# A decoder block on one core: seven warm-up products at the start, and half of x2 transposed by VectorE and moved by transfers

### What is the reference?

```python
def _L0_cond_ref(x, weights, condition):
    W = weights[condition]
    return jnp.einsum('bct,bcd->bdt', x, W)
...
    q = rms_norm(hidden_states @ Wq + bq, gq)
    k = rms_norm(hidden_states @ Wk + bk, gk)
    v = hidden_states @ Wv + bv
    attn = jax.nn.softmax(jnp.einsum('bhqd,bhkd->bhqk', q, k) * scale, axis=-1)
    out = jnp.einsum('bhqk,bhkd->bhqd', attn, v)
    return out @ Wo + bo
...
    # u: (batch, 32 channels, 512); K: one kernel of 512 for each channel
    y = jnp.fft.irfft(uf * kf[None], n=n)[..., :Lq]
    y = y + u * D[:, None]
    return y * mask[:, None, :]
...
    base_out = jnp.matmul(x, kernel) + bias
    Ax = jnp.einsum('bri,bti->btr', A_eff, x_flat)
    delta_flat = jnp.einsum('bor,btr->bto', B_eff, Ax)
...
    x = x + attention(cond(x))
    x = x + ffn(cond2(x))
```

### What was edited?

At the start, TensorE does seven warm-up products in place of five ahead of the one-hot product. ScalarE and VectorE handle the first two mixed tiles before they split the first weights, and VectorE makes the whole copies (mix_f) later in its order.

At the end, the groups of x are placed so that even groups are the half that unit 6 completes. In unit 6, after each group is accumulated, VectorE transposes it in blocks of 32x32 into x2_turn; ScalarE then issues 16 transfers from x2_turn into x2p. The odd groups still go through TensorE and ScalarE; the last of them is accumulated, transposed and copied in two halves. x2p has a new layout, in which the copy writes whole rows and the convolution's stationary operand is read at a stride of 32 elements. The load of ffn_raw stands later in SyncE's order, the transposes of the low-rank sums (a_turn, b_turn) come in unit 6 and no longer in unit 7, and two warm-up products in place of five stand ahead of the convolution.

```diff
@@ -46,6 +46,7 @@
 O_BANK = (0, 1, 6, 7)
 OUT_BANK = (6, 7, 4, 5)
 GROUP_ORDER = (3, 0, 1, 2)
+GROUP_AT = (0, 2, 4, 6, 1, 3, 5, 7)
 UNITS = ((3, 1), (3, 0), (0, 0), (0, 1), (1, 0), (1, 1), (2, 0), (2, 1))
 HG = G // 2
 NCOND, NLORA, RANK = 16, 16, 32
@@ -148,12 +149,13 @@
             [("mix_f", [P, KC, TOK], F32)],
             [("wv_raw", [P, 4, 2, 512], F32)],
             [("p_blocks", [P, OCT, HG, P], F32)],
-            [("x2p", [P, SEQ, KC, BATCH], F32)])
-
-        (las_nat, las_t, lbs_nat, lbs_t, kzero), (sm_s, turns, prod), (y_tok, o_stage) = overlay(
+            [("x2p", [P, KC, G, BPG, SEQ], F32)])
+
+        (las_nat, las_t, lbs_nat, lbs_t, kzero), (sm_s, turns, prod), (x2_turn,), (y_tok, o_stage) = overlay(
             [("las_nat", [P, KC, 32], F32), ("las_t", [P, KC, RANK], F32),
              ("lbs_nat", [P, KC, RANK], F32), ("lbs_t", [P, KC, 32], F32), ("kzero", [32, P], F32)],
             [("sm_s", [P, OCT, HG, 32], F32), ("turns", [P, 16, 32], F32), ("prod", [P, 16, 32], F32)],
+            [("x2_turn", [P, KC, KC, HG, SEQ], F32)],
             [("y_tok", [P, 2, FEAT], F32), ("o_stage", [P, 2, FEAT], F32)])
         u_tab = prod
         k_sb = turns[:, 0:8, :]
...
@@ -312,7 +315,7 @@
         @block.sync
         def _(sp):
             def load_x(n):
-                sp.dma_start(x_nat[:, 2 * n:2 * n + 2, :], x_rows[:, 2 * n:2 * n + 2, :]).then_inc(x_in[n], 16)
+                sp.dma_start(x_nat[:, 2 * n:2 * n + 2, :], x_rows[:, GROUP_AT[2 * n]:GROUP_AT[2 * n] + 3:2, :]).then_inc(x_in[n], 16)
             for n in range(2):
                 sp.dma_start(cond_nat[NCOND * n:NCOND * n + NCOND], cond_w.rearrange("n c d -> n (c d)")).then_inc(cond_in, 16)
...
@@ -446,14 +449,14 @@
             load_unit(6)
             next_weights(5)
             load_unit(7)
-            sp.wait_ge(pv_mm, OCT * 8)
-            sp.dma_start(ffn_raw[:], ffn_w.rearrange("(c p) n -> p c n", p=P)).then_inc(ffn_in, 16)
             sp.wait_ge(turned, 2)
             sp.wait_ge(soft, 6 * 7 + 1)
             sp.dma_start(toep0[:], bass.AP(kpad.tensor, 0, [[1, P], [PADL, 16], [1, 512]])).then_inc(toep_in0, 16)
             for c in range(KC):
                 for q in range(4):
                     sp.dma_start(a_scr[quadrant(q), c, :, RANK:], a_turn[quadrant(c), :, q, :]).then_inc(lora_out, 16)
+            sp.wait_ge(pv_mm, OCT * 8)
+            sp.dma_start(ffn_raw[:], ffn_w.rearrange("(c p) n -> p c n", p=P)).then_inc(ffn_in, 16)
             for q in range(4):
                 sp.dma_start(b_scr.rearrange("r g (c q o) -> q r (g c) o", q=4, o=32)[q],
                              b_turn[quadrant(q)].rearrange("r g c o -> r (g c) o")).then_inc(lora_out, 16)
...
@@ -817,7 +823,7 @@
                     mm(bank(to, P), tile, tile, start=True, stop=True)
             pe.wait_ge(const_ok, 1)
-            spin(5, ones[:, :], 7)
+            spin(7, ones[:, :], 7)
             pe.wait_ge(cond_in, 48)
             pe.wait_ge(hot_ok, 1)
             pe.wait_ge(fill_ok, 2)
...
@@ -1110,28 +1116,31 @@
                     if n == 0 and g == 1:
                         kern()
-            def transpose_x2(g):
-
-                pe.wait_ge(acc_ok, HG * 6 + g + 1)
-                if g >= 4:
-                    pe.wait_ge(x2p_ok, g - 3)
-                for c in range(KC):
-                    last = nc.tensor.transpose(bank(PV_BANK[g % 4])[:, P * c:P * c + P], acc[:, g, P * c:P * c + P], ident[:, :])
+            def transpose_x2(g, part=range(KC), to=None):
+
+
+                for c in part:
+                    last = nc.tensor.transpose(bank(PV_BANK[g % 4] if to is None else to)[:, P * c:P * c + P], acc[:, g, P * c:P * c + P], ident[:, :])
                 last.then_inc(xt_mm, 1)
             attend(7)
             project_first(7)
             pe.wait_ge(alo_ok, OCT * 8)
-            for g in range(4):
-                transpose_x2(g)
             project_second(7, 0)
             project_second(7, 1)
+            pe.wait_ge(acc_ok, HG * 7 + 1)
             transpose_x2(4)
             project_second(7, 2)
+            pe.wait_ge(acc_ok, HG * 7 + 2)
             transpose_x2(5)
             project_second(7, 3)
+            pe.wait_ge(acc_ok, HG * 7 + 3)
             transpose_x2(6)
-            transpose_x2(7)
+            pe.wait_ge(acc_ok, HG * 7 + 4)
+            transpose_x2(7, range(0, 2))
+            pe.wait_ge(acc_ok, HG * 7 + 5)
+            pe.wait_ge(x2p_ok, 1)
+            transpose_x2(7, range(2, 4), PV_BANK[0])
             def convolve(u):
@@ -1146,7 +1155,7 @@
                 for c in range(KC):
                     for q in range(BPG):
                         ch = 4 * u + q
-                        last = mm(bank(2 + u % 2)[quadrant(q), P * c:FEAT], x2p[:, ch, c, :],
+                        last = mm(bank(2 + u % 2)[quadrant(q), P * c:FEAT], x2p[:, c, :, :, ch].rearrange("p g b -> p (g b)"),
                                   backwards(toep[:, ch % 16, P * c:FEAT]), start=(c == 0), stop=(c == KC - 1),
                                   tile_position=(0, 32 * q))
                 last.then_inc(conv_mm, 1)
@@ -1162,8 +1171,9 @@
                                                ident[:, :])
                 last.then_inc(turn_mm, 1)
-            spin(5, ident[:, :], 7)
-            pe.wait_ge(x2p_ok, G)
+            spin(2, ident[:, :], 7)
+            pe.wait_ge(x2_moved, 16 * BPG * KC)
+            pe.wait_ge(x2p_ok, HG + 1)
             convolve(0)
             for u in range(1, 8):
                 convolve(u)
@@ -1255,10 +1265,12 @@
                     sc.activation(mix_f[:, :, tok], src, ACT.Copy)
                 sc.activation(mix_hi[:, :, tok], src, ACT.Copy).then_inc(mixhi_ok, 1)
+            for n in range(2):
+                mix_out(n)
             act.wait_ge(w_in[0], 32)
             sc.activation(w_hi[0][:, 0:4, :].rearrange("p b n -> p (b n)"),
                           w_raw[0][:, 0:4, :].rearrange("p b n -> p (b n)"), ACT.Copy).then_inc(whi0_ok, 1)
-            for n in range(G):
+            for n in range(2, G):
                 mix_out(n)
             act.wait_ge(prm_mm, 1)
             sc.activation(params[:].rearrange("p n h -> p (n h)"), bank(1, 288), ACT.Copy).then_inc(prm_ok, 1)
@@ -1478,14 +1490,22 @@
                     exp_scores(n + 2)
-            def x2_out(g):
-
-                act.wait_ge(xt_mm, g + 1)
-                sc.activation(x2p[:, :, :, BPG * g:BPG * g + BPG].rearrange("p s c b -> p c b s"),
-                              bank(PV_BANK[g % 4]).rearrange("p (c b s) -> p c b s", c=KC, b=BPG), ACT.Copy).then_inc(x2p_ok, 1)
-
-            for g in range(G):
-                x2_out(g)
+            act.wait_ge(x2_turned, HG)
+            for b in range(BPG):
+                for k in range(KC):
+                    act.dma_start(x2p[quadrant(k)].rearrange("p c (g e) b s -> p e b (c g) s", e=2)[:, 0, b],
+                                  x2_turn[quadrant(b), k].rearrange("p c g s -> p (c g) s")).then_inc(x2_moved, 16)
+
+            def x2_out(n, g, part=slice(0, KC), at=None):
+
+                act.wait_ge(xt_mm, n)
+                sc.activation(x2p[:, part, GROUP_AT[g], :, :],
+                              bank(PV_BANK[g % 4] if at is None else at).rearrange("p (c b s) -> p c b s", c=KC, b=BPG)[:, part], ACT.Copy).then_inc(x2p_ok, 1)
+
+            for n in range(1, 4):
+                x2_out(n, n + 3)
+            x2_out(4, 7, slice(0, 2))
+            x2_out(5, 7, slice(2, 4), PV_BANK[0])
             act.wait_ge(ffn_in, 16)
             sc.activation(ffn_hi[:].rearrange("p c n -> p (c n)"), ffn_raw[:].rearrange("p c n -> p (c n)"),
                           ACT.Copy).then_inc(fhi_ok, 1)
@@ -1562,15 +1582,26 @@
                 src = bank(2 + n % 6).rearrange("p (c t) -> p c t", c=KC)
                 dve.wait_ge(mixhi_ok, n + 1)
                 v.tensor_tensor(mix_lo[:, :, tok], src, mix_hi[:, :, tok].bitcast(F32), ALU.subtract).then_inc(mixlo_ok, 1)
-                if n not in MIXF_ACT:
-                    v.tensor_copy(mix_f[:, :, tok], src).then_inc(mixf_ok, 1)
-
+
+            def mix_whole(n):
+
+                tok = slice(P * MIX_ORDER[n], P * MIX_ORDER[n] + P)
+                v.tensor_copy(mix_f[:, :, tok], bank(2 + n % 6).rearrange("p (c t) -> p c t", c=KC)).then_inc(mixf_ok, 1)
+
+            mix_out(0)
+            mix_whole(0)
+            mix_out(1)
             dve.wait_ge(whi0_ok, 1)
             v.tensor_tensor(w_lo[0][:, 0:4, :].rearrange("p b n -> p (b n)"),
                             w_raw[0][:, 0:4, :].rearrange("p b n -> p (b n)"),
                             w_hi[0][:, 0:4, :].rearrange("p b n -> p (b n)").bitcast(F32), ALU.subtract).then_inc(wlo_ok, 1)
-            for n in range(G):
+            for n in range(2, 6):
                 mix_out(n)
+            mix_whole(2)
+            mix_whole(4)
+            mix_out(6)
+            mix_whole(6)
+            mix_out(7)
```

(47 more changed lines are left out.)

### What does the profiler show before the change?

One profiled execution on the slowest core, in us unless ns is written; L12 is line 12 of the kernel. 1 busy time (PEld: TensorE's weight loads), 2 busy tenths in 40 slices (PEclk: granted clock), 3 DMA queues, 4 the chain that ended last, 5 costly groups with the idle time before them and its releaser, 6 DMA issues.

```text
span 803.7 us, 15196 instructions
## 1 busy us (share of the span) xinstructions
PE 795.6 (99%) x6093; PEld 651.7 (81%) x6093; DVE 643.1 (80%) x646; ACT 332.2 (41%) x374; POOL 520.5 (65%) x451
## 2 busy tenths in 40 slices
PE   9999999999999999999999999999999999999998
PEld 7777888888888888888888888888888888888466
DVE  7799888888888888987889769989899888861442
ACT  4655555555555555572222226322422331322520
POOL 4999887333333333428998995979999999910420
PEclk9999999999999999999999999999999999999999
DMA  7031111111111111304434421456404813418502
GB/s 207 28 85 50 52 52 52 53 52 52 52 52 52 52 52 42 115 2 157 182 139 180 180 105 55 169 79 187 157 1 157 316 61 147 157 50 257 127 18 88
DMA packets 80735, 81.87 MB, mean 102 GB/s; under 512 B 26044, under 2 KB 61212, under 8 KB 78652
## 3 DMA queue, kind: packets, MB, share of 16 engines
q1 hardware_dynamic: 80188, 81.24, 31.2%
q10 hardware_dynamic: 512, 0.13, 0.1%
HBM read 64.97 MB, written 16.40 MB: 101 GB/s over the span
## 4 chain that ended last, share of the span: by engine, by line
PE 91%; DVE 3%; POOL 3%; ACT 2%; DMA 1%; issue 1%; SPq 0%; DVEq 0%; POOLq 0%
PE psum L862 13%; PE psum L864 12%; PE psum L863 12%; PE psum L808 7%; PE psum L810 7%; PE psum L809 7%; PE psum L1061 7%; PE psum L1090 4%; PE psum L1092 4%; PE psum L1091 4%; PE psum L1078 3%; PE psum L1080 3%; PE psum L1079 3%; PE psum L901 3%; PE psum L1149 1%; DMA w_raw<-in_wk 1%
## 5 line engine op out<-in xcount | busy, mean ns | idle before, releaser
L506 POOL TENSOR_TENSOR w_raw<-w_raw 128x256 f32<-128x256 f32 x31 | 45.1, 1454 | 123.1 <-DMA w_raw<-in_wk 122.6
L862 PE MATMUL psum<-t_hi,w_hi 128*128 128x512 f32 x248 | 100.5, 405 | 0.0
L864 PE MATMUL psum<-t_hi,w_lo 128*128 128x512 f32 x248 | 96.5, 389 | 0.0
L863 PE MATMUL psum<-t_lo,w_hi 128*128 128x512 f32 x248 | 96.5, 389 | 0.0
L1370 ACT ACTIVATE sq<-qk_sb 128x1024 f32<-128x1024 f32 x31 | 32.9, 1063 | 140.7 <-issue 127.5
L1637 DVE TENSOR_TENSOR sumsq<-sumsq,sq 128x1024 f32<-128x1024 f32 x62 | 80.2, 1295 | 0.0
L1409 ACT ACTIVATE at_hi<-psum,params 128x512 fp32r<-128x512 f32 x64 | 44.0, 688 | 69.6 <-PE psum L1061 69.6
L862 PE MATMUL psum<-mix_hi,w_hi 128*128 128x512 f32 x186 | 72.5, 390 | 0.2 <-DVE w_lo L1541 0.2
L863 PE MATMUL psum<-mix_lo,w_hi 128*128 128x512 f32 x186 | 72.4, 389 | 0.0
L864 PE MATMUL psum<-mix_hi,w_lo 128*128 128x512 f32 x186 | 72.4, 389 | 0.0
L1541 DVE TENSOR_TENSOR w_lo<-w_raw,w_hi 128x1792 fp32r<-128x1792 f32 x30 | 61.4, 2047 | 1.5 <-ACT w_hi L1246 1.5
(11 more groups left out here) (287 smaller groups left out, 2130.2 us busy)
## 6 DMA issues: line engine op xcount, KB each, us to landing
v_sb<-v_scr_dram SPq DMA_DIRECT2D x6, 2048.0 KB, 7.9
v_scr_dram<-v_sb SPq DMA_DIRECT2D x9, 1024.0 KB, 3.9
w_raw<-in_wq SPq DMA_DIRECT2D x32, 256.0 KB, 2.9
w_raw<-in_wk SPq DMA_DIRECT2D x32, 256.0 KB, 3.2
wv_raw<-in_wv SPq DMA_DIRECT2D x16, 512.0 KB, 4.4
toep<-kpad_dram SPq DMA_DIRECT2D x2, 4096.0 KB, 14.5
wo_raw_a<-in_wo SPq DMA_DIRECT2D x4, 1024.0 KB, 5.2
wo_raw_b<-in_wo SPq DMA_DIRECT2D x4, 1024.0 KB, 5.2
```

The source lines that it names most:

```text
L862: mm(bank(n), wh, hi[:, c, tok], start=(i == 0), stop=False)
L863: mm(bank(n), wh, lo[:, c, tok], start=False, stop=False)
L864: last = mm(bank(n), wl, hi[:, c, tok], start=False, stop=(i == 1))
```

### How fast was the old version?

| | before |
|---|---|
| time, median of 3 runs | 806.79 us (804.92 to 807.19) |
| the profiled execution | 805.49 us, span 803.7 us |
| TensorE products busy | 795.6 us, 99% of the span |
| VectorE busy | 643.1 us, 80% |
| ScalarE busy | 332.2 us, 41% |
| GpSimd busy | 520.5 us, 65% |
| chain that ended last | 91% on TensorE |

### What was predicted before the run?

TensorE, busy 99% of the span, was taken to bound the kernel, so gains count only where it waits or runs at half pace. 806.8 - 1.3 (opening) - 2.3 (end) = 803.2 us, range 801.0 to 807.0.

### Faster or slower?

New time over old: 0.996, so close to no change.

| | before | after |
|---|---|---|
| median | 806.17 us (804.92 to 807.44, 7 runs) | 803.22 us (802.58 to 805.62, 7 runs) |
| ratio to before | | 0.996 (95%: 0.9947 to 0.9972) |
| the profiled execution | 805.49 us, span 803.7 | 805.62 us, span 803.5 |

The account below looks back on a forecast made before the run.

Parts of the forecast that it names:

- the opening: Kernel start: no gap before the one-hot product, mostly full pace, and the GpSimd chain moving as well; gain 1.3 us.
- the end: Before the convolution: transposes off TensorE and shorter last copies; convolution starts near 744.0 instead of 746.33, gain 2.3 us.
- The transposes: End: sixteen transposes of the first half of x2 leave TensorE's path, at some 0.11 us each, 1.8 us.
- the last copies: End: the last two copies out of PSUM, halved and contiguous, should end some 0.6 us sooner after the last projection.
- The transfers: End: 16 transfers issued by ScalarE from about 720, 1.0 us each; last lands near 741, 3 us to spare.
- The slower way that was named: End: 2 us per issue, last landing near 755, convolution 8 us late, about 813 us; slower by over 0.3%: chance 0.11.
- the one-hot product would take near 2 us: Opening: with seven warm-ups and no gap, the product runs mostly at full pace, near 2 us instead of 3.75.
- the mix product start near 7.7 us: Opening: with seven warm-ups, the mix product starts near 7.7 us instead of 9.02.
- the 0.3 us that was said: Opening: with seven warm-ups, the one-hot product starts about 0.3 us later.
- the chain through GpSimd moves as well: Opening: VectorE's 1.22 us weight split goes behind the first mixed tile, so GpSimd's chain moves and the gain reaches the end.

### Why was the prediction right in the sum, and where a step failed?

The prediction was 803.2 us, as 806.8 less 1.3 for the opening and 2.3 for the end; the median is 803.22. That the two meet so closely is luck. The forecast was a saving of 3.6 us and the measured one is 2.95, 806.17 less 803.22, since the kernel before, 806.79 us in its first three runs, has a median of 806.17 over seven. And one step of the opening failed.

**Main cause.** The larger and surer part is the end, where ScalarE's last copies and sixteen transposes delayed the convolution. From the last addition of the sixth unit to the first product of the convolution it took 34.22 us before and 31.66 in each of the three profiles that have the new end: 2.56 us. With the end alone the kernel took 804.71 us where before took 806.26, 0.9979 of it (0.9970 to 0.9988), so 1.6 to 1.7 us are left of the 2.56 in the time.

**The end: 2.3 us was predicted, 2.56 measured in that stretch, and about 0.8 is paid back elsewhere.** The transposes were put at 1.8 us and the last copies at 0.6, which is 2.4, entered as 2.3. With the transposes on TensorE again and the rest of the change kept, the stretch took 33.38 us: 1.72 us is the transposes, and 0.84 the halved and contiguous copies together with the shorter warm-up ahead of the convolution, which the prediction did not name. Before the change and after it, the copies and the warm-up end within 0.02 us of each other (746.27 and 746.29, 745.78 and 745.80), so by these rows neither alone would have given it all; they were not run apart.

Left out were two prices. One is that of the new layout: the convolution's weight loads, at a stride of 128 bytes, take 163 ns and not 109, its rounds are 2.94 us apart and not 2.88, and from its start to the last output it takes 54.41 to 54.90 us in four profiles with the new layout (mean 54.56) and 54.04 to 54.18 in four with the old one (mean 54.10): 0.46 us, about eight rounds at 0.06. The rounds are as slow without any transfer, so it is the stride. The Trainium skill, page SBUF — State Buffer, section "Door 1: The DMA port swizzle", says that SBUF has 16-byte lines and that each access which crosses to a new one pays a penalty; by that rule every element of such a load pays, and the trace agrees as far as the loads are longer.

The other price lies outside the span: an execution's time exceeds its span by 2.1 to 2.2 us in the kernels with the 16 transfers and by 1.7 to 1.9 in all others, also with the transfers and VectorE's transposes of x2 taken out and the rest of the change kept. That is some 0.35 us; what takes it is open. So 2.56 - 0.46 - 0.35 leaves about 1.75 us by the rows, and the time of the end alone says 1.6 to 1.7.

**The transfers did not hold up the convolution, as predicted.** It was said that issuing sixteen takes about 16 us and that the last lands some 3 us early. They took 15.50 and 13.81 us to issue in the two profiles of the change, and the last landed at least 1.3 us before the convolution in the first and 3.3 in the second. The slower way that was named, 2 us for each issue and a time of 813 us, did not come about.

**The opening: 1.3 us was predicted, and this step failed in two places.** First, it was said that without a gap ahead of it the one-hot product would take near 2 us and the mix product start near 7.7 us. In the profiles with seven warm-up products the product took 3.34, 3.00, 2.76, 2.33 and 2.09 us, and the mix product started at 8.63, 8.30, 8.12, 7.70 and 7.59; with five it took 3.75 in all three profiles, behind a gap of about 0.6 us. Nor did the longer warm-up delay the product by the 0.3 us that was said: it started at 4.14 to 4.28 us in place of 4.12. No gap was left in any of the five with seven. The granted clock reads 1.0 in all, so it is the records that tell the pace: four at half pace, as at 1.2 GHz, take the 3.75 (0.94 us each, where the mix product takes 0.116 for a quarter of the columns), and the shorter lengths mean that the switch to the pace of 2.4 GHz falls at a different point in each execution. The prediction took the best case for the usual one: a mean of 8.07 us for the mix product, so 0.95 us gained and not 1.3. The Trainium skill, page TensorE: Matmul & The Clock Gate, section "Part 1: The HAM clock gate", says that it is "run-variable", and that the same kernel shows 6, 11 or 14 slow products depending on the phase at its start; the five lengths here agree with that.

Second, it was said that the chain through GpSimd moves as well, since the 1.22 us split of the first weights leaves its front. It does leave it, but it then runs beside GpSimd's third sum: the split takes 1.80 us and the sum 1.60 in place of 0.74, in all five profiles of the new order and in none of the three of the old. From GpSimd's first sum to VectorE's split of the third head's weights it takes 24.2 us in the old order and 24.9 to 25.0 in the new, so about 0.75 us goes back into the chain. Up to the third head's split it is 27.8 us from the landing of the first weights in the old order (27.83, 27.82, 27.82) and 28.3 us from the start of the mix product in the new (28.27 to 28.31 in five profiles). The Trainium skill, page GPSIMD Engine Reference, section "1. Specifications", has GpSimd share its SBUF interfaces with VectorE, with contention when a VectorE instruction has two SBUF inputs; both of these subtract one SBUF operand from another, and the trace agrees: 0.74 us for the sum alone, 1.60 beside the split.

These two distances explain why the halves of the opening win little by themselves. Warm-up alone moved the mix product by 1.43 us and the third head's split by 0.22, as much as the weights happened to land earlier; the order alone put that split at 37.26 us, 0.5 us later than before. Together they bring it to 36.90, 36.61, 36.41 and 36.00 us, a mean of 36.48, against 36.88 for the three profiles in the old order (36.76, 37.35, 36.54): 0.4 us, not 1.3.

**What stays open.** The times give the opening more than these rows do: alone 0.9989 of before (0.9975 to 1.0003), about 0.9 us, and 1.7 us on top of the new end (804.71 against 802.97). Also with TensorE doing all transposes the kernel took 2.1 us off (804.13 against 806.26), of which the rows of its end explain about 0.4. The rows of the opening account for 0.4 on average, with a spread of 0.9 between single executions. From the third head's split to the sixth unit, where the code is the same in all, single executions took 674.30 to 677.31 us, and one profile of a kernel is too little to say whether the opening changes anything there. So it is shown that the end is worth about 1.75 us by its rows and 1.0 to 2.4 by time; the opening's share is some 0.4 to 1.7 us and not settled more closely, and that the prediction's 1.3 lies inside is no proof of its step.

### What carries over to other kernels?

Before counting a saving on the busiest engine, follow the second chain that ends at the same point: here, with the longer warm-up alone, TensorE was 1.4 us early at the mix product and the third head only 0.2, because the sums on GpSimd started from a transfer. Moving work out of the front of a chain can put it beside a later link and slow that one: here the split and GpSimd's sum took 1.80 and 1.60 us side by side, 1.22 and 0.74 apart. And measure a tail by the distance between two events on the same engine sequence: that distance repeated to 0.01 us, while spans of the same kernel differed by 2.9 us. Compare the times with the spans as well: here 0.35 us of the gain was lost where no row shows it.

### What was unexpected of the hardware?

- The same one-hot product of four 512-column records took from 2.09 to 3.34 us in five executions with no idle time ahead of it.
- A stationary operand of 32 columns read at a stride of 32 float32 elements loaded in 163 ns, a contiguous one in 109; with four tile positions at work only 0.06 us was seen of it in a round of 32 products.
- VectorE's split of 1,024 columns (two SBUF operands) and GpSimd's sum of 256 columns slowed each other: 1.22 to 1.80 us and 0.74 to 1.60 us.
- The time of an execution exceeded its span by 2.1 to 2.2 us with 16 more transfers on ScalarE's queue, and by 1.7 to 1.9 us without them.
- ScalarE's copy of 512 columns out of PSUM took 2.07 us for two when written transposed and 2.07 us for four when written in rows.
